# Attention steps that alternate: projections on even steps, the values of two steps on odd ones

### What is the reference?

```
x : (16, 2048, 1024) f32
# attention: 16 heads of 64, causal
n = layernorm(x)
q, k, v = n @ w_q, n @ w_k, n @ w_v
p = softmax(mask(q k^T / 8))
x = x + (p v) @ w_o^T
# feed-forward
h = gelu(block-diagonal "rails"(layernorm(x)))   # 1024 -> 16384
x = x + h @ w_cproj^T
```

### What was edited?

Values go to odd steps only: an odd step does those of two steps (a block's first ones wait for step 5, in block 0 for step 3), and the sums from DS stand ahead of them. Projections go to even steps only, with twice the share in each. The reciprocal and the multiplication after a block come one step later, and the first step with output projections in the last head pair shifts by two.

```diff
--- before.py
+++ after.py
@@ -106,10 +106,10 @@
     def queue(self, s, p):
 
         if p == 7:
-            out = [(("O", 0, ec), 6) for ec in range(8)]
-            out += [(("O", 1, ec), 14) for ec in range(8)]
+            out = [(("O", 0, ec), 8) for ec in range(8)]
+            out += [(("O", 1, ec), 16) for ec in range(8)]
             out += [(("M", 0), 24), (("S", 0), 24)]
-            out += [(("O", 2, ec), 26) for ec in range(6)]
+            out += [(("O", 2, ec), 28) for ec in range(6)]
             return out + [(("M", 1), 38), (("S", 1), 38)]
         v = [("V", p // 2 + 1, 4 * (p % 2) + i) for i in range(4)] if p < 6 else []
         out = [(("K", p + 1, sp), 0) for sp in range(4)]
@@ -124,8 +124,9 @@
         queue = self.queue(s, p)
         total = sum(sum(cols_of(u)) for u, _ in queue)
         weights = [step_of(i)[4] + 200 for i in range(NSTEP)]
+        weights = [weights[i] * (i % 2 == 0) for i in range(NSTEP)]
         if p == 7:
-            weights = [0] * 6 + weights[6:]
+            weights = [0] * 8 + weights[8:]
         elif p == 6:
             weights = weights[:37] + [0] * 3
         spent = 0
@@ -135,9 +136,9 @@
             while k < len(queue):
                 unit, first = queue[k]
                 behind = {"SK": ("K", unit[1], 3), "SQ": ("Q", unit[1], 3), "BP": ("SQ", unit[1])}.get(unit[0])
-                if behind and self.done[behind] + 1 > p * NSTEP + i and i < NSTEP - 1:
+                if behind and self.done[behind] + 1 > p * NSTEP + i and i < NSTEP - 2:
                     break
-                if (first > i or spent >= goal) and i < NSTEP - 1:
+                if (first > i or spent >= goal or i % 2) and i < NSTEP - 2:
                     break
                 if j == 0:
                     self.order.append(unit)
@@ -304,7 +305,7 @@
 
     def value_slot(n):
         p, b, kt, _, _ = step_of(n)
-        return p * NSTEP + OFF[b] + max(kt + 1, 3)
+        return p * NSTEP + OFF[b] + max(kt + 1 | 1, 5 if b else 3)
 
     values_in = {n: [] for n in range(LAST + 4)}
     pairs_in = {n: [] for n in range(LAST + 4)}
@@ -315,7 +316,7 @@
         values_in[value_slot(n)].append(n)
         if kt % 2 == 0 and kt < 4 * b:
             sums_in[n + 2].append(n)
-            pairs_in[n + 3].append(n)
+            pairs_in[n + (5 if kt == 0 else 3)].append(n)
         if kt == 4 * b + 3:
             ends_in[n] = (p, b)
 
@@ -454,7 +455,7 @@
                 for j in range(len(cols_of(unit))):
                     beside(s, unit, j)
 
-            for n in range(LAST + 1):
+            for n in range(LAST + 2):
                 if n < LAST:
                     p, b, kt, c0, w = step_of(n)
                     if n >= 2:
@@ -474,6 +475,16 @@
                     ins.then_inc(g.score.sem, g.score.tick(s, n))
                     for unit, j in plans[s].fill[n]:
                         beside(s, unit, j)
+                for v in pairs_in[n]:
+                    p, b, kt, _, _ = step_of(v)
+                    if kt == 0:
+                        pe.wait_ge(g.rlog.sem, g.rlog.at(s, p, b - 1))
+                    pe.wait_ge(g.dsum.sem, g.dsum.at(s, v))
+                    for h in range(2):
+                        ins = pe.matmul(bank(5)[64 * h:64 * h + 64, :], ones[:, 0:64],
+                                        DS[(kt // 2) % 2][:, 512 * h:512 * h + 512],
+                                        start=(kt == 0), stop=False, tile_position=(0, 64 * h))
+                    ins.then_inc(g.dmm.sem, g.dmm.tick(s, v))
                 for v in values_in[n]:
                     p, b, kt, c0, w = step_of(v)
                     diag = kt >= 4 * b
@@ -501,14 +512,6 @@
                                             EX[v % 6][:, 512 * h:512 * h + w],
                                             start=(kt == 0), stop=(kt == 4 * b + 3), tile_position=(0, 64 * h))
                     ins.then_inc(g.value.sem, g.value.tick(s, v))
-                for v in pairs_in[n]:
-                    p, b, kt, _, _ = step_of(v)
-                    pe.wait_ge(g.dsum.sem, g.dsum.at(s, v))
-                    for h in range(2):
-                        ins = pe.matmul(bank(5)[64 * h:64 * h + 64, :], ones[:, 0:64],
-                                        DS[(kt // 2) % 2][:, 512 * h:512 * h + 512],
-                                        start=(kt == 0), stop=False, tile_position=(0, 64 * h))
-                    ins.then_inc(g.dmm.sem, g.dmm.tick(s, v))
 
             tail = plans[s].tail
             for i, unit in enumerate(tail):
@@ -654,8 +657,8 @@
                                PS[:, 1024 * (n % 2):1024 * (n % 2) + 1024].rearrange("p (h c) -> p h c", h=2)[:, :, 0:w],
                                AF.Exp, scale=0.125, bias=bias[p % 2][:, b:b + 1]
                                ).then_inc(g.expo.sem, g.expo.tick(s, n))
-                if n - 2 in ends_in:
-                    reciprocal(s, *ends_in[n - 2])
+                if n - 3 in ends_in:
+                    reciprocal(s, *ends_in[n - 3])
                 for chore in plans[s].chores_act[n]:
                     if chore[0] == "square":
                         square(s, chore[1], chore[2])
@@ -666,7 +669,7 @@
                     else:
                         bound(s, chore[1])
             for n in range(LAST, LAST + 4):
-                if n == LAST + 1:
+                if n == LAST + 2:
                     reciprocal(s, 7, 3)
                 for chore in plans[s].chores_act[n]:
                     if chore[0] == "mean":
@@ -864,8 +867,8 @@
                         dve.wait_ge(g.dmm.sem, g.dmm.at(s, v - 4))
                     dve.tensor_tensor(DS[(kt // 2) % 2][:], EX[v % 6][:], EX[(v + 1) % 6][:], ALU.add
                                       ).then_inc(g.dsum.sem, g.dsum.tick(s, v))
-                if n - 3 in ends_in:
-                    normalized(s, *ends_in[n - 3])
+                if n - 4 in ends_in:
+                    normalized(s, *ends_in[n - 4])
                 for unit, j in plans[s].fill[n]:
                     if j == len(cols_of(unit)) - 1:
                         evacuate(s, unit, 6 + plans[s].number[unit] % 2)
```

### Where does the old version spend its time?

The page is one execution under the profiler, slowest core; times in us unless marked ns, Lnnn a source line. Parts: engine busy times, 40 slices in busy tenths (PEclk is TensorE's granted clock), DMA queues, the critical chain, the costliest instruction groups (busy, mean ns, idle before and its releaser), DMA issues.

```text
span 3249.5 us, 45341 instructions; the slowest of 8 cores (3230.2 to 3249.5 us)
## 1 busy us (share of the span) xinstructions
PE 2804.6 (86%) x14752; PEld 1126.1 (35%) x14752; DVE 1685.2 (52%) x2777; ACT 1292.0 (40%) x1236; POOL 170.6 (5%) x242
## 2 busy tenths in 40 slices
PE   4788888887797877978779899997969999999999
PEld 2333332232233332323324433332324444444444
DVE  4545555466554554545544344444565454555544
ACT  3366676653132211322111177777543323232230
POOL 0010000000000000000001100000000000000001
PEclk8899999898898998989989999999989999999999
DMA  7233424014676676757766401013013343434346
GB/s 148 46 79 86 97 46 130 14 46 131 191 234 186 211 222 190 234 183 208 213 193 208 85 8 21 8 32 106 3 63 140 141 146 136 148 136 145 141 153 207
DMA packets 132943, 415.47 MB, mean 128 GB/s; under 512 B 41072, under 2 KB 57712, under 8 KB 103920
## 3 DMA queue, kind: packets, MB, share of 16 engines
q1 hardware_dynamic: 54928, 277.02, 24.8%
q0 software_dynamic: 77792, 135.54, 18.1%
HBM read 376.09 MB, written 88.08 MB: 143 GB/s over the span
## 4 chain that ended last, share of the span: by engine, by line
PE 55%; DMA 23%; DVE 9%; issue 8%; ACT 5%; DVEq 0%; ACTq 0%; SPq 0%; POOLq 0%; POOL 0%
PE PS L539 29%; DMA prepf<-wcp 10%; DMA wS<-prepf 10%; PE PS L340 5%; PE PS L494 5%; PE PS L470 4%; PE PS L349 3%; DVE prepf L795 3%; PE PS L366 3%; ACT EX L653 2%; PE PS L417 1%; DVE ln L731 1%; DMA W<-wS 1%; PE PS L508 1%; DMA x<-xt 1%
## 5 line engine op out<-in xcount | busy, mean ns | idle before, releaser
L539 PE MATMUL PS<-slot,W 128*128 128x512 bf16 x7168 | 1638.9, 386 | 208.3 <-DMA W<-wS 100.4
L539 PEld LDWEIGHTS PS<-slot,W 128*128 128x128 bf16 x7168 | 685.9, 99 | 1094.2 <-issue 343.6
L627 ACT ACTIVATE slot<-PS 128x2048 bf16<-128x2048 f32 x256 | 480.6, 1877 | 1304.4 <-PE PS L417 1304.3
L900 DVE TENSOR_TENSOR x<-x,PS 128x512 f32<-128x512 f32 x896 | 604.7, 685 | 704.0 <-PE PS L539 703.2
L653 ACT ACTIVATE EX<-PS,bias 128x1024 bf16<-128x1024 f32 (+3 forms) x640 | 623.1, 983 | 318.3 <-PE PS L470 311.5
L827 DVE TENSOR_TENSOR slot<-slot,slot 128x2048 bf16<-128x2048 bf16 x256 | 311.1, 1219 | 0.4
L494 PE MATMUL PS<-EX,vst 128*64 128x512 bf16 (+3 forms) x1280 | 226.4, 371 | 86.4 <-DVE EX L858 48.3
L470 PE MATMUL PS<-qT,kT 64*128 64x512 bf16 (+3 forms) x1280 | 235.9, 365 | 6.8 <-ACT EX L653 6.5
L865 DVE TENSOR_TENSOR DS<-EX,EX 128x1024 bf16<-128x1024 bf16 x192 | 132.4, 689 | 164.1 <-ACT EX L653 137.9
L795 DVE TENSOR_TENSOR prepf<-prepf 128x512 bf16<-128x512 bf16 x224 | 95.2, 425 | 212.2 <-DMA prepf<-wcp 193.8
L340 PE MATMUL PS<-ln,wks 128*128 128x512 bf16 x512 | 155.8, 406 | 39.0 <-DVE ln L731 30.2
(11 more groups left out here) (81 smaller groups left out, 1276.0 us busy)
## 6 DMA issues: line engine op xcount, KB each, us to landing
W<-wS SPq DMA_DIRECT2D x224, 1024.0 KB, 5.3
wS<-prepf POOLq DMA_DIRECT2D x56, 1024.0 KB, 5.3
prepf<-wcp POOLq DMA_DIRECT2D x56, 512.0 KB, 6.8
x<-xt SPq DMA_DIRECT2D x12, 2048.0 KB, 25.0
y<-x POOLq DMA_DIRECT2D x64, 256.0 KB, 4.1
xs<-xt SPq DMA_DIRECT2D x4, 2048.0 KB, 11.7
wS<-prepa POOLq DMA_DIRECT2D x8, 1024.0 KB, 5.7
wqs<-wq POOLq DMA_DIRECT2D x16, 256.0 KB, 6.5
```

What stands on the lines that cost most here:

```text
L539: ins = pe.matmul(bank(e), W[k % 3][:, e * 1024 + j * 128:e * 1024 + j * 128 + 128], op[:, j * 512:(j + 1) * 512], start=(j == 0 and ph in ...
L627: act.activation(slot[where[u][blk]][:, (r % 2) * 2048:(r % 2) * 2048 + 2048], PS[:, 2048:4096], AF.Gelu).then_inc(g.gelu.sem, g.gelu.tick ...
L900: dve.tensor_tensor(to, to, bank(e), ALU.add).then_inc(g.add.sem, g.add.tick(s, u, idx))
```

### How long did it take before?

| | |
|---|---|
| median of 3 runs | 3259.05 us (3257.82 to 3265.49) |
| the profiled execution | 3251.12 us |
| span of its slowest core, core 6 (all: 3230.2 to 3249.5) | 3249.5 us |
| TensorE busy with products, of the span | 86% |
| VectorE, ScalarE busy | 52%, 40% |
| chain that ended last: TensorE | 55% of the span |
| attention of the second sequence, 1900 to 2100 us: TensorE, VectorE, ScalarE busy | 92%, 49%, 73% |
| granted TensorE clock there | 1.00 |
| attention of the first sequence, 120 to 340 us: the same | 87%, 54%, 67%, clock 0.96 |

### Did it help?

The kernel now needs 1.5% more time.

The changed kernel takes 3313.8 us (median of 4 runs, 3304.64 to 3315.8) against 3262.27 us for the kernel before on the same chip: a ratio of 1.015, 95% interval 1.0121 to 1.0179. It is slower by some 50 us.

A forecast was written before the change was run, and what follows sets the result against it. The prediction took TensorE to set the pace in both attention stages. 70 us saved on turns, less 12 and 24 us of waits, left 34; with a few given back by old waits it took 36 off: 3223 us, range 3185 to 3256.

The forecast's parts named there:

- The turns: Attention stages: TensorE's turns between tile shapes cost 0.115 us each; 38 fewer on each of 16 head pairs save 70 us.
- The first values of a head pair: Values of each head pair's first block, already waiting 1.45 us, wait 0.8 us more on each of 16: 12 us.
- Scores behind the late reciprocal: Three longer blocks: step 5's scores wait some 0.5 us behind reciprocal and Exp, 48 times: 24 us, partly replacing old waits.
- The step that failed: Both attention stages: TensorE sets the pace; in the second, VectorE and ScalarE are idle half and a quarter of the time.
- The other side: Odd steps: values wait 0.3 us for the Exp just before, 272 times, 82 us, giving 3271 us; slower had chance 0.09.

The follow-up runs named there:

- the two edits: Changed kernel with no projection starting in the step where its bank's last user ends: 3288.4 us; changed kernel with a head pair's first values in step 5: 3279.0 us.

### Why was the prediction wrong?

The forecast was 3223 us with a range of 3185 to 3256 and a chance of 0.83 of faster; the kernel took 3313.8 us, 1.5% slower.

**Main cause.** The change saved the turns that it was to save, 66 us, but TensorE's waits in the attention grew from 166 to 264 us, and the lower clock behind them added 23 us more: 121 us against 66. The root is the projections on even steps alone. They are what TensorE does while ScalarE and VectorE work on a tile; bunched, they are missing in every second step, and they collide on their two PSUM banks. With that half of the change alone the kernel took 3378.0 us (ratio to the kernel before 1.0358); with the values' half alone (projections in each step) 3258.1 us, no difference (0.9993). Bunching need not lose, though: with the same alternation, but no projection started in the step in which its bank's last user ends, and a head pair's first values two steps later, the kernel took 3244.9 us (0.9964, 0.9941 to 0.9988). Those two waits, with the clock, are what made the changed kernel slower; 60 us more of waits than in the kernel before remain and keep the gain small.

**The turns: right.** The prediction took 0.115 us for a turn of TensorE between shapes of tile and 38 turns fewer per head pair, 70 us. Over the attention of both sequences the time in turns fell from 189 to 123 us, 66 us for 516 recorded turns, 0.13 us each; five more arrangements, with 1051 to 1422 recorded turns, lie on the same line within 1 us. Another way to part turns from waits in the same traces gives 58 us and 0.11 us each, so the price is 0.11 to 0.13 us. The Trainium skill, in TensorEngine Tiling (Array Packing), section Key Properties, says that changing the tiling mode drains the TensorE; the trace agrees in that each such change costs time, 0.11 to 0.13 us.

**The first values of a head pair: right in size, but what follows was left out.** The prediction put 0.8 us more of waiting on each of 16, 12 us. Idle time there grew from 23 to 37 us (mean of the 8 cores). Not in the sum was that a wait of 2.46 us in place of 1.45 is followed by a stretch at the lower clock: the next pairs of 512 columns stood 0.39 us apart in place of 0.21. With these values moved to step 5 the kernel took 3279.0 us, 35 us less than the changed one.

**Scores behind the late reciprocal: right in kind, too dear on balance.** The prediction had them wait 24 us at the starts of the three longer blocks, partly in place of old waits. They waited 34 us there and the first sums 10, where before values had waited 38: the old waits were replaced almost whole, and some 7 us came on top. This term did not make the forecast wrong.

**The step that failed: the waits were counted at block starts alone.** The forecast took all other steps as paced by TensorE and gave them no new wait. It compared the engines' total busy time (VectorE and ScalarE idle for half and a quarter of it) where order mattered. What it left out: projections starting in the step in which their bank's last user ends, 48 times against 12 before. Waits for VectorE's copy out of the bank came to 71 us against 26, longer where VectorE adds first, and that addition waits for an Exp (2.91 us in one such step). Values inside the blocks, for a mask or an Exp, waited 36 us against 21, and sums for VectorE's additions 24 against 3. Taking the collisions away alone gave some 20 us (3288.4), since most of these waits moved to masks, scores and sums.

**The other side.** The strongest way to slower was put as odd steps' values waiting for the Exp just before, 0.3 us each, 3271 us. The round of scores, Exp and VectorE did win, but in the changed kernel the values' waits for Exp or mask did not grow in sum (81 us against 90); scores, projections and sums waited, and the clock fell. 0.09 for slower was far too low.

**The clock: left out.** Granted clock in the second sequence's attention fell from 0.98 to 0.94. With the collisions gone and the first values in step 5, bursts of projections as dense as before or denser, time at the lower clock (1.2 GHz) fell from 132 to 78 us. So it follows the waits, not the bursts. Of the changed kernel's 213 stretches at the lower clock in the attention of all cores, 149 began close to a wait of over 2.3 us (from 1.5 us before its end to 5 us after it) and 63 more close to one of 1 to 2.3 us; of moments taken at random 17% lie as close to a wait over 2.3 us and 40% to one over 1 us. The Trainium skill, in TensorE: Matmul & The Clock Gate, section What's actually happening, has the throttled state as the default, which activity releases; the trace agrees in that 212 of these 213 stretches begin in or behind idle time. Length alone does not decide: the values' half alone has few waits over 2.3 us (49 on all cores) and still spent 110 us at half clock against 74, and 157 of its 180 stretches began close to waits of 1 to 2.3 us. Why so many of those counted there (152 of 384) and so few in the changed kernel (54 of 303) is not settled.

### What carries over to other kernels?

Filler work on the busiest engine hides the latency of the others; before bunching it to save a fixed cost per switch, write down for each step what stands between an operation and the result it needs, and which buffer's last user ends in the same step. Busy shares can't show this. Count a wait at more than its length where TensorE's clock can drop behind it (here 23 us on 98). Check whether a new wait comes on top of an old one or takes its place: at the starts of the longer blocks 45 us stood where 38 had stood. And expect a wait that is taken away to come back in part elsewhere: the two edits took 13 and 27 us off the sum of TensorE's waits, though the first removed 70 us of them where it acted.

### What did the runs show of the hardware?

- Behind a wait of TensorE over 2.3 us a stretch at half clock began close by (from 1.5 us before to 3.5 us after its end) in 149 of 234 cases in the changed kernel, behind one of 1 to 2.3 us in 54 of 303; of moments taken at random, 11% have such a beginning as close. With the values' half of the change alone the shorter waits had it in 152 of 384 cases.
- A turn between the three shapes of tile costs 0.11 to 0.13 us, whichever way the account is drawn, and much the same in seven arrangements with 1051 to 1633 of them.
- Waits moved rather than went: removing 70 us of waits for evacuation shortened the sum of all waits by 13 us.
